# Attention's three kinds of matmul in 64x32 tiles, in two phases, with two score slots and a ring of six exponentials

## The edit

Every matmul of the attention stage is made for tiles of 64 rows by 32 columns, eight at a time. Scores: each slot's two matmuls become eight, issued one slot at a time (each half step, three ahead) into two slots instead of three. Values and side pieces: each product over 128 rows is split into an upper and a lower half of 64 rows; in the first phase the upper half adds into one bank and the lower half into another, and in the second phase the two exchange banks. A phase waits for the phase before it. The freed slot 2 holds the two value banks, slot 3 the two side banks. The exponentials go to a ring of six (four of `p_sb` and two parts of `area`) instead of four. VectorE handles the hidden blocks in pairs and reads both side tiles after the last phase.

```diff
-HIDDEN_KTS, OUT_KTS, PROJECTION_KT, BEFORE_PROJECTION = [0, 2, 4, 6, 8, 10, 13, 14], [0, 2, 4, 6, 8, 10, 12, 14], 11, 6
-FIRST_HIDDEN_KTS = [4, 6, 7, 9, 10, 12, 13, 14]
+HIDDEN_AT, FIRST_HIDDEN_AT, PROJECTION_AT, BEFORE_PROJECTION = [0, 6, 12, 24], [6, 12, 18, 24], 18, 6
+HIDDEN_TERMS, OUT_TERMS, OUT_HALF_STEPS = 6, 3 * HB, 24
+RING, AHEAD = 6, 3
...
             h_hi, h_lo = (p_half[:, i * HB * CHUNK:(i + 1) * HB * CHUNK].rearrange("p (m n) -> p m n", m=HB) for i in range(2))
-            o_bank, side = slot[3][:, 0:CHUNK], slot[3][:, CHUNK:]
+            ring = [p_sb[:, i, :] for i in range(4)] + [area[:, 0:SLOT], area[:, 3 * SLOT:4 * SLOT]]
+            o_banks, side = slot[2], slot[3]
+            o_halves = o_banks[:, :].rearrange("p (k n) -> p k n", k=2)[:, :, 0:HALF_TOK]
+            side_pairs = side[:, :].rearrange("p (k n) -> p k n", k=2)[:, :, 0:HALF_TOK].rearrange("p k (t n) -> p k t n", t=CT // 2)
...
-                        if n % 2 == 0:
-
-                            act.wait_ge(pv_done, UNITS2 * TILES * b + n // 2 + 1)
-                        act.activation(p_sb[:, n % 4, :], slot[n % 3][:, :], ACT.Exp, scale=0.25 / GROW ** 2).then_inc(exp_done, 1)
+                        if n % 2 == 0 and UNITS2 * TILES * b + n // 2 > 0:
+
+                            act.wait_ge(pv_done, UNITS2 * TILES * b + n // 2 + 3 - RING // 2)
+                        act.activation(ring[n % RING], slot[n % 2][:, :], ACT.Exp, scale=0.25 / GROW ** 2).then_inc(exp_done, 1)
...
@@ -859,7 +880,7 @@
                 def evict(b, n):
                     u = UNITS2 * b + n
                     hold(dve, pv_done, TILES * (u + 1) + 2)
-                    dve.stream_shuffle(o_sb[:, n % 2, :], o_bank, O_ROWS[n % 2]).then_inc(o_read, 1)
+                    dve.stream_shuffle(o_sb[:, n % 2, :].rearrange("p (k n) -> p k n", k=2), o_halves, O_ROWS[n % 2]).then_inc(o_read, 1)
                     hold(dve, o_read, u + 2)
 
                 def first_sums():
...
+                def hidden_pair(b, i, d):
+                    n = HB * (HALVES * b + i) + 2 * d
+                    dve.wait_ge(hid2_made, n + 2)
+                    for z in range(2):
+                        dve.tensor_scalar(hid_one[:, z, :], side[:, z * CHUNK:z * CHUNK + HALF_TOK], b1_grown[:, 2 * d + z:2 * d + z + 1], 0.0,
+                                          ALU.add, ALU.max).then_inc(hid2_read, 1)
+                    dve.wait_ge(hid2_read, n + 2)
+                    for z in range(2):
+                        step(dve.tensor_copy(hid_hi[:, 2 * d + z, :], hid_one[:, z, :]))
+                    step.settle()
+                    for z in range(2):
+                        dve.tensor_tensor(hid_lo[:, 2 * d + z, :], hid_one[:, z, :], hid_hi[:, 2 * d + z, :], ALU.subtract).then_inc(hid2_ready, 1)
+                    hold(dve, hid2_ready, n + 2)
...
+                def rows_of(r):
+                    return slice(HALF * r, HALF * (r + 1))
...
+                def projection_part(b, n, t, phase):
+
+                    a, g, c_ = PAIRED_UNITS[n]
+                    if t == 0 and phase == 0:
+                        projection_free(b, n)
+                    else:
+                        turns.taken()
+                    for r in range(2):
+                        z = r ^ phase
+                        tok = (2 * z + t) * P
+                        for j in range(P // ROW):
+                            mm = pe.matmul(side[ROW * j:ROW * (j + 1), z * CHUNK + t * P:z * CHUNK + (t + 1) * P],
+                                           att[rows_of(r), tok + ROW * j:tok + ROW * (j + 1)], wo_pair[rows_of(r), a, :],
+                                           start=(phase == 0), stop=(phase == 1), skip_group_check=True)
+                    if t == 1 and phase == 1:
+                        mm.then_inc(out_made, 1)
+                    else:
+                        turns.given(mm)
...
+                def hidden_part(b, i, d, phase, terms):
+
                     tok = slice(HALF_TOK * i, HALF_TOK * (i + 1))
+                    products = (w1_hi, xt_hi), (w1_hi, xt_lo), (w1_lo, xt_hi)
+                    if phase == 0 and terms[0] == 0:
+                        hidden_free(b, i, d)
+                    else:
+                        turns.taken()
+                    for n in terms:
+                        (w, src), f = products[n // 2], n % 2
+                        for r in range(2):
+                            z = r ^ phase
+                            for j in range(P // ROW):
+                                at = (2 * d + z) * P + ROW * j
+                                mm = pe.matmul(side[ROW * j:ROW * (j + 1), z * CHUNK:z * CHUNK + HALF_TOK], w[rows_of(r), f, at:at + ROW],
+                                               src[rows_of(r), f, tok], start=(n == 0 and phase == 0),
+                                               stop=(n == HIDDEN_TERMS - 1 and phase == 1), skip_group_check=True)
+                    if phase == 1 and terms[-1] == HIDDEN_TERMS - 1:
+                        mm.then_inc(hid2_made, 2)
+                    else:
+                        turns.given(mm)
+
+                def second_out_part(b, i, phase, terms):
+
                     h = HALVES * b + i
+                    products = (hid_hi, w2_hi), (hid_hi, w2_lo), (hid_lo, w2_hi)
+                    if phase == 0 and terms[0] == 0:
                         pe.wait_ge(hid2_read, HB * (h + 1))
+                    else:
+                        turns.taken()
+                    for n in terms:
+                        m, (src, w) = n // 3, products[n % 3]
+                        if phase == 0 and n % 3 == 0:
                             pe.wait_ge(hid2_ready, HB * h + m + 1)
+                        for r in range(2):
+                            z = r ^ phase
+                            for j in range(P // ROW):
+                                at = z * P + ROW * j
+                                mm = pe.matmul(side[ROW * j:ROW * (j + 1), z * CHUNK:z * CHUNK + D], src[rows_of(r), m, at:at + ROW],
+                                               w[rows_of(r), m, :], start=(n == 0 and phase == 0),
+                                               stop=(n == OUT_TERMS - 1 and phase == 1), skip_group_check=True)
+                    if phase == 1 and terms[-1] == OUT_TERMS - 1:
+                        mm.then_inc(net2_made, HT)
+                    else:
+                        turns.given(mm)
...
@@ -1404,6 +1478,8 @@
                         next_state(1)
                         between()
                         carried(0)
+                        if before is not None:
+                            pe.wait_ge(o_read, UNITS2 * b + 1)
                         smooth(2)
                         carried(1)
                         next_state(2)
...
@@ -1455,44 +1532,67 @@
                                 else:
                                     hold(pe, q_next_in, 16 * 2 * len(Q_PART) * b)
                                     hold(pe, m_next_in, 16 * 2 * b)
-                        for n in (2 * kt, 2 * kt + 1):
-
-                            at = STEPS * unit + n
-                            pe.wait_ge(exp_done, UNITS2 * STEPS * b + at - 2 + 3)
-                            if at == 2:
+
+                        pe.wait_ge(exp_done, UNITS2 * STEPS * b + n - 1 + 3)
+                        pair = GH // 2 * g + n % 2
+                        for r in range(2):
+                            rows_ = slice(HALF * r, HALF * r + ROWS)
+                            for j in range(P // ROW):
+                                at = kt * P + ROW * j
+                                mm = pe.matmul(slot[n % 2][ROW * j:ROW * (j + 1), r * CHUNK:(r + 1) * CHUNK], k_st[rows_, pair, at:at + ROW],
+                                               q_st[rows_, pair, c_ * CHUNK:(c_ + 1) * CHUNK], start=True, stop=True, skip_group_check=True)
+                        mm.then_inc(scores_made, 1)
+
+                    def values(unit, kt, phase):
+
+                        a, g, c_ = PAIRED_UNITS[unit]
+                        u = UNITS2 * b + unit
+                        if kt == 0 and phase == 0:
+                            pe.wait_ge(o_read, u + 1)
+                            if unit == 0:
                                 pe.wait_ge(ff_read, CHUNKS * b + 1)
-                            for k in range(2):
-                                pair, rows_ = GH // 2 * g + n % 2, slice(HALF * k, HALF * k + ROWS)
-                                mm = pe.matmul(slot[at % 3][:, k * CHUNK:(k + 1) * CHUNK], k_st[rows_, pair, kt * P:(kt + 1) * P],
-                                               q_st[rows_, pair, c_ * CHUNK:(c_ + 1) * CHUNK], start=True, stop=True)
-                            mm.then_inc(scores_made, 1)
-
-                    scores(0, 0)
-                    for unit, (a, g, c_) in enumerate(PAIRED_UNITS):
-                        u = UNITS2 * b + unit
```

(180 more changed lines are left out.)

## The computation

```python
def mha(xin, wq, bq, wk, bk, wv, bv, wo, bo):      # 8 heads of 16, 2048 tokens
    scores = einsum('bshd,bthd->bhst', q, k) / sqrt(16)
    o = einsum('bhst,bthd->bshd', softmax(scores), v).reshape(b, s, 128)
    return o @ wo.T + bo

def attn(x):
    x1 = layernorm(x[:, :, :128] + mha(x[:, :, :128], ...1), g1, be1)
    xs = holt(x, 0.1, 0.1)[:, :, :128]             # exponential smoothing along tokens
    x2 = layernorm(xs + mha(xs, ...2), g2, be2)
    y = concatenate([x1, x2], -1)
    return layernorm(y + relu(y @ w_ff1.T + b_ff1) @ w_ff2.T + b_ff2, g_ff, be_ff)

xn = layernorm(x)
out = x + attn(xn) + relu(xn @ W1 + b1) @ W2 + b2
```

## Where the time went without the edit

| | |
|---|---|
| time, median of 3 runs | 2518.11 us (2517.74 to 2518.77) |
| profiled execution, span | 2517.1 us |
| PE, busy | 2449.2 us (97%), 29,057 matmuls |
| PEld, busy | 963.6 us (38%) |
| ACT, busy | 2181.0 us (87%) |
| ACT, the 2048 exponentials (L744), busy | 1902.2 us, mean 1029 ns |
| ACT, idle ahead of the exponentials, all for the scores (L1466) | 61.6 us |
| DVE, busy | 1342.0 us (53%) |
| chain that ended last, PE's share | 92% |
| values (L1492), busy | 1068.0 us, 8192 matmuls |
| scores (L1466), busy | 621.5 us, 4096 matmuls |
| side pieces (L1252), busy | 214.9 + 214.8 us, 12,288 matmuls |

### Profiler output for the unedited kernel

One profiled execution on the slowest core, in us unless ns is written; L12 is line 12 of the kernel. 1 busy time (PEld: TensorE's weight loads), 2 busy tenths in 40 slices (PEclk: granted clock), 3 DMA queues, 4 the chain that ended last, 5 costly groups with the idle time before them and its releaser, 6 DMA issues.

```text
span 2517.1 us, 66734 instructions
## 1 busy us (share of the span) xinstructions
PE 2449.2 (97%) x29057; PEld 963.6 (38%) x29057; DVE 1342.0 (53%) x3059; ACT 2181.0 (87%) x2419; POOL 382.6 (15%) x375
## 2 busy tenths in 40 slices
PE   6899999999999999999999999999999999999995
PEld 4233333336633333334653333333564333333354
DVE  5344445557734445555774444444676444455576
ACT  5899999986499999997569999999657999999952
POOL 1200110003510020000440002000063000100053
PEclk9999999999999999999999999999999999999998
DMA  8100220006110030000610003000151001200001
GB/s 222 56 19 18 46 41 12 6 6 129 51 44 18 19 61 10 10 6 6 145 60 19 18 18 62 10 10 6 58 93 52 10 10 30 42 10 10 6 30 44
DMA packets 49677, 95.96 MB, mean 38 GB/s; under 512 B 7888, under 2 KB 32464, under 8 KB 48992
## 3 DMA queue, kind: packets, MB, share of 16 engines
q1 hardware_dynamic: 42880, 76.92, 11.2%
q0 software_dynamic: 6496, 14.69, 3.7%
HBM read 57.45 MB, written 34.08 MB: 36 GB/s over the span
## 4 chain that ended last, share of the span: by engine, by line
PE 92%; ACT 3%; DVE 2%; DMA 1%; POOL 1%; issue 1%; SPq 0%; DVEq 0%; ACTq 0%; POOLq 0%
PE slot L1492 37%; PE slot L1466 22%; PE slot L1252 17%; PE slot L1525 5%; PE slot L1541 5%; PE slot L1370 2%; ACT p_sb L744 1%; POOL p_sb L618 1%; PE slot L1379 1%; PE slot L1317 1%; PE slot L1361 1%; PE slot L1355 1%; PE slot L1334 1%; ACT area L759 1%; ACT p_sb L760 1%
## 5 line engine op out<-in xcount | busy, mean ns | idle before, releaser
L744 ACT ACTIVATE p_sb<-slot 128x1024 f32<-128x1024 f32 x2048 | 1902.2, 1029 | 61.6 <-PE slot L1466 61.6
L1492 PE MATMUL slot<-p_sb,v_sb 128*17 128x512 f32 x8192 | 1068.0, 595 | 6.4 <-ACT p_sb L744 6.0
L1466 PE MATMUL slot<-q_st,k_st 50*128 50x512 f16 x4096 | 621.5, 382 | 6.1 <-ACT p_sb L744 3.2
L1466 PEld LDWEIGHTS slot<-q_st,k_st 50*128 50x128 f16 x4096 | 117.1, 94 | 875.0 <-ACT p_sb L744 870.7
L923 DVE SCALAR_TENSOR_TENSOR second<-slot,second 128x256 f32<-128x256 f32 x64 | 27.2, 425 | 594.0 <-PE slot L1252 594.0
L1492 PEld LDWEIGHTS slot<-p_sb,v_sb 128*17 128x17 f32 x8192 | 181.7, 96 | 222.9 <-ACT p_sb L744 205.3
L911 DVE TENSOR_SCALAR hid_one<-slot,b_grown 128x256 f32<-128x256 f32 x256 | 123.9, 484 | 235.4 <-PE slot L1252 234.6
L1252 PE MATMUL slot<-w_parts,hid_parts 128*32 128x256 f16 x6144 | 214.9, 274 | 0.0
L1252 PE MATMUL slot<-xt_parts,w_parts 128*32 128x256 f16 x6144 | 214.8, 274 | 0.0
L1252 PEld LDWEIGHTS slot<-w_parts,hid_parts 128*32 128x32 f16 x6144 | 141.4, 96 | 110.0 <-issue 108.6
L1252 PEld LDWEIGHTS slot<-xt_parts,w_parts 128*32 128x32 f16 x6144 | 141.1, 96 | 110.3 <-issue 108.6
(11 more groups left out here) (117 smaller groups left out, 1734.9 us busy)
## 6 DMA issues: line engine op xcount, KB each, us to landing
part_dram<-p_sb SPq DMA_DIRECT2D x16, 1024.0 KB, 4.1
xn<-x SPq DMA_DIRECT2D x16, 512.0 KB, 4.9
second<-x SPq DMA_DIRECT2D x32, 256.0 KB, 3.1
ffn_dram<-second SPq DMA_DIRECT2D x32, 256.0 KB, 2.0
area<-ffn_dram SPq DMA_DIRECT2D x16, 512.0 KB, 5.3
out<-area SPq DMA_DIRECT2D x15, 512.0 KB, 3.3
k_st<-part_dram SPq DMA_DIRECT2D x24, 256.0 KB, 11.6
k_st<-part_dram POOLq DMA_DIRECT2D x48, 128.0 KB, 3.9
```

Of the source, the lines that this page charges most:

```text
L744: act.activation(p_sb[:, n % 4, :], slot[n % 3][:, :], ACT.Exp, scale=0.25 / GROW ** 2).then_inc(exp_done, 1)
L1466: mm = pe.matmul(slot[at % 3][:, k * CHUNK:(k + 1) * CHUNK], k_st[rows_, pair, kt * P:(kt + 1) * P], q_st[rows_, pair, c_ * CHUNK:(c_ + 1) ...
L1492: mm = pe.matmul(o_bank[ROW * j:ROW * j + DK + 1, :], v_sb[:, a, kt, GH * g + j, :], p_sb[:, n % 4, (j % 2) * CHUNK:(j % 2 + 1) * CHUNK], ...
```

## Expected

The prediction took ScalarE's exponentials to bound the attention stage. Of its wait for scores, about 23 us over four batches, half was taken as gained: 2518 - 12 = 2506 us, range 2490 to 2560.

## Timing with the edit

Run time went up by 16.7%.

The changed kernel takes 2942.49 us, median of 5 runs (2920.13 to 2948.51), against 2518.46 us of the kernel before in the same session. The ratio is 1.167, with a 95% interval of 1.1633 to 1.1707. The profiled execution took 2918.6 us, 401.5 us more than before.

What follows compares the result with a forecast made beforehand.

Steps and rivals of the forecast that it cites:

- Issue does not stand against it.: TensorE in attention: eight weight loads and four matmuls had started within 0.06 us, so the doubled instruction count should fit.
- the path: What sets the end in attention: only ScalarE's wait for scores, 3.5 us in 300, about 23 us over four batches.
- The count: TensorE's matmuls in attention: taken as doubled, eight tiles at half the rows doing what four did.
- The array's time: TensorE in attention: 0.1 us saved per tile shape change, falling to about 1.65 us a key tile against ScalarE's 1.86.
- That ScalarE bounds: Attention stage: even without TensorE's waits, 2048 exponentials remain that cannot run faster; the change leaves them as they are.
- half of it as gained: ScalarE's wait for scores in attention: of about 23 us some returns at unit ends, so 12 us come off 2518.
- The rival that I named: Attention: two slots and waiting phases make TensorE miss 2048 half steps by 0.05 us, 100 us; slower by over 0.2%: 0.31.

## Review

### Why the prediction was wrong

The prediction was 2506 us, in a range of 2490 to 2560; the kernel took 2942 us. The main cause of the measured outcome is the supply of instructions to TensorE: where one late block of 256 instructions followed another, it came 3.9 us after it (median of 232), which is 66 instructions a us, while the attention stage at ScalarE's pace would need 148 instructions per key tile of 1.86 us, 80 a us. Stops exactly at these block borders make up 390.9 us, and the attention stages grew by 396.0 us.

**The step that failed: "Issue does not stand against it."** It rested on a row of the trace before in which eight weight loads and four matmuls had started within 0.06 us. That row shows how fast TensorE starts instructions that it already has. It says nothing of how fast new ones reach it. The test for that is a long stretch with many instructions, and the kernel before has none in its attention stage: 26.5 a us, a block in 9.5 us. The profile before could only leave the question open, and the narrow range took it as closed. With it fell the path: I put nothing but ScalarE's wait for scores on it, and in the changed kernel the chain that ended last is 77% matmuls, 11% time without a visible wait and 7% ScalarE.

**The count was wrong as well.** I spoke of doubled matmuls. Only the matmuls of the side pieces (the products of the plain net that TensorE does between scores and values) are doubled. The values are cut into two halves of rows and two halves of queries, the scores into four pieces of 32 keys, so a key tile's values go from 8 matmuls to 32 and its scores from 4 to 16; TensorE's instructions a key tile go from 50 to 148. A true doubling would be 100 instructions. The kernel with bf16 values and a third of the side products left out has that number, 9 late blocks in place of 356, and took 2499.66 us; with f32 values and all the work no run has it.

**The array's time was right.** I estimated about 1.65 us a key tile for TensorE. The chain shows 0.22 us for a slot's scores, 0.43 for a phase of values, and 0.33 for 24 side matmuls, of which a key tile has 24 on average: 2 x (0.22 + 0.43) + 0.33 = 1.63 us. About 0.1 us a change of the tiles' shape was to go, and as much went: a side piece over the same columns takes 0.66 us (2 x 0.33) for what had taken 0.77, and two slots' scores 0.44 us for 0.54. That the change of shape was the reason was not tried by itself. The Trainium skill, "TensorEngine Tiling (Array Packing)", Key Properties, says that changing the tiling mode drains TensorE; these 0.1 us fit it.

**That ScalarE bounds did not hold in the changed kernel; it holds where instructions are not late.** With bf16 values and a third of the side products left out, ScalarE's idle time ahead of the exponentials fell from 61.6 to 45.7 us, and the kernel was 0.8% faster than before (interval 0.6 to 1.0%). I had put the wait inside the stages at 23 us (3.5 us in 300 gives 22 over their 1922) and half of it as gained, 0.5%. That kernel does less work, so it does not show the gain of the change itself. Idle time was also not all there was to win. Before, records of exponentials last 1029 ns but 47% of them start within 0.906 us of the one ahead, so a start up to 0.1 us late shows no idle time. On average they started 0.940 us apart before and 0.927 us in that kernel (63% within 0.906), and its four stages took 1894.0 us, 28.0 us less.

**The rival that I named had the right direction, a quarter of the size and the wrong reason.** I gave 2620 us, 102 us more than before, for phases that wait for each other and for two slots; the loss was 424 us. With bf16 values, all of those waits kept, the kernel took 2551.81 us; when each values matmul was then issued twice, so that the instructions were as many as in the changed kernel again while a phase took half as long, it took 2885.98 us. With f32 values, phases and slots as in the changed kernel and a third of the side products left out, it took 2713.53 us.

The Trainium skill, "Runtime: NRT & Kernel Launch", Instruction fetch mechanics, says that an engine's instruction memory is refilled in 16 KiB blocks of 256 instructions, fetched by the engine's sequencer while it runs the block at hand, and that the cost of a border is "mostly hidden". The trace agrees on the block: stops 256 instructions apart, packets of 16,384 bytes. On the cost it agrees for the kernel before, where a block lasts 9.5 us and no stop is seen. For the changed kernel the measurement differs, and it decides: 390.9 us of stops at 356 borders, about 1.1 us each.

### What to carry to other kernels

Before a matmul is cut into smaller ones, count TensorE's instructions (an f32 matmul here counts four, weight loads included) per us at the pace of the engine that bounds: variants of this kernel ran 54 a us with almost no late block, lost a little (1.4%) at 61, and did not pass 66. Time of the array and time of the instructions are two limits; a denser use of the array by more and smaller tiles moves toward the second. In a trace the sign is "issue" idle time in the middle of a group that waits for nothing, at starts that lie 256 instructions apart.

### What the runs showed of the hardware that was not expected

A next block came on a chain of its own, and not well ahead: at the median of the 356 stops the packet started 1.26 us after the block before had begun, and TensorE went on 2.44 us after the packet's start, although the packet itself took about 1 us (0.92 to 1.06 in the three shown). From the end of the packet to going on it was 1.39 us at the median, 1.23 to 1.58 in nine of ten. The packet did not start sooner where there was time: in the kernel with bf16 values and a third of the side products left out, whose blocks last 4.55 us, it still started 1.11 us after the block before had begun. This points to the length of the chain rather than bandwidth as the limit: the instruction queue's packets took 1.5% of the DMA engines' time. Nothing that shortens the chain was tried.

In the kernels with bf16 values the granted clock was lower. From 150 to 450 us its mean was 0.91 of the full 2.4 GHz in the kernel with a third of the side products left out, where TensorE was busy 227 of 300 us and waited for ScalarE: short stretches at half clock, 1.2 GHz, between longer ones at 2.4. It was 0.97 with the values issued twice (busy 214 us) and 0.99 in the changed kernel (busy 261 us). In the first of these no cost of the clock can be seen: ScalarE, which bounds there, was busy 299 of the 300 us.
